# A recurrence with a quantised feed-forward: mask and identity from VectorE, setup and first exact step in another order

## The edit

Mask and identity are made on VectorE (a scan counts 1 to 32, a transpose turns it, a comparison gives the 32x32 identity, four copies put it into `ident`), and GpSimd's affine_select goes. ScalarE fills `select` and `ones` first. The load of h's weights goes behind two small loads. VectorE makes the first diagonal before the weights; the weights' whole parts have a semaphore of their own, so that grid products don't wait for the split parts. In step 0 VectorE also sums x's first 8 sequences (`fold_first_x`), and the order on all engines differs. A few semaphores and the memsets' order follow.

```diff
-        ZEROS = (3, 6)
+        ZEROS = (4, 7)
...
             sp.dma_start(w_rep[X][:, :, :], inp["wx_rep"]).then_inc(w_loaded[X], 16)
-            sp.dma_start(w_rep[H][:, :, :], inp["wh_rep"]).then_inc(w_loaded[H], 16)
             sp.dma_start(h_first[:, :], inp["cond_own"]).then_inc(loaded, 16)
             sp.dma_start(b_col[:, :], inp["b"]).then_inc(loaded, 16)
+            sp.dma_start(w_rep[H][:, :, :], inp["wh_rep"]).then_inc(w_loaded[H], 16)
...
             nc.gpsimd.memset(ident[:, :], 0.0).then_inc(ident_zero, 1)
-            pool.wait_ge(ident_zero, 1)
-            nc.gpsimd.affine_select(out=ident[:, :], in_=ident[:, :], compare_op=ALU.not_equal, fill=1.0,
-                                    base=0, pattern=[[-1, P]], channel_multiplier=1).then_inc(ident_ready, 1)
...
-            pool.wait_ge(x_ready, 4)
-            pool.wait_ge(quarters_ready, 1)
-            x_diagonal(1)
             for t in range(EXACT):
                 negate(X, t, 0)
+                if t == 0:
+                    pool.wait_ge(x_ready, 4)
                 pool.wait_ge(prefix_ready[H], PARTS * (t + 1))
                 negate(X, t, 1)
+                if t == 0:
+                    x_diagonal(1)
...
-            pe.wait_ge(weights_ready, 3)
             pe.wait_ge(ones_set, 1)
             pe.wait_ge(biases_ready, 2)
             pe.wait_ge(x_first_diag, 1)
-            for part in (x_grid, x_low):
-                for g in HALVES[0]:
-                    part(0, g)
-            pe.wait_ge(weights_ready, 6)
-            pe.wait_ge(plain_loaded, 16 * 5)
+            pe.wait_ge(whole_ready[X], 2)
+            for g in HALVES[0]:
+                x_grid(0, g)
...
                 if t == 0:
+                    pe.wait_ge(weights_ready, 3)
+                    for g in HALVES[0]:
+                        x_low(0, g)
                     pe.wait_ge(x_first_diag, 2)
                     for g in HALVES[1]:
                         x_grid(0, g)
-                side_work(t, 0)
+                    pe.wait_ge(whole_ready[H], 2)
+                if t:
+                    side_work(t, 0)
...
                 if t == 0:
                     for g in HALVES[1]:
                         x_low(0, g)
+                    pe.wait_ge(plain_loaded, 16 * 5)
+                    side_work(t, 0)
+                    pe.wait_ge(weights_ready, 6)
...
             act.wait_ge(units_set, 2)
+            nc.scalar.copy(select[:, :, :, :].rearrange("p e g k -> p (e g k)"),
+                           unit[:, 0:1].broadcast_to([P, 2 * G * P])).then_inc(zeroed, 1)
+            nc.scalar.copy(ones[:, :], unit[:, 1:2].broadcast_to([P, 512])).then_inc(ones_set, 1)
...
                     for g in HALVES[1]:
                         x_grid(0, g)
-                side_work(t, 0)
+                else:
+                    side_work(t, 0)
                 for g in range(G):
                     copy_grid(H, h_prod[:, g, :], g, t)
-                    fold_x(t, ROWS_BESIDE_GRID[g], ROWS_BESIDE_GRID[g + 1])
+                    if t:
+                        fold_x(t, ROWS_BESIDE_GRID[g], ROWS_BESIDE_GRID[g + 1])
                 if t == 0:
                     for g in HALVES[1]:
                         x_low(0, g)
-                    make_x_odd(0, 1)
+                    side_work(t, 0)
                 side_work(t, GRID_SLOT)
                 for i, half in enumerate(HALVES):
                     for g in half:
                         copy_low(H, h_prod[:, g, :], g, t)
                     negate(H, t, i)
+                if t == 0:
+                    make_x_odd(0, 1)
                 if more_x:
                     for g in HALVES[0]:
                         x_grid(t + 1, g)
-                fold_x(t, ROWS_BESIDE_GRID[-1], OWN // 2)
+                if t:
+                    fold_x(t, ROWS_BESIDE_GRID[-1], OWN // 2)
...
+            setup(v.memset(mask[:, :], 1.0))
+            settle()
+            setup(v.tensor_tensor_scan(count[:, :], mask[:, :], mask[:, :], 0.0, ALU.mult, ALU.add))
+            settle()
+            setup(v.transpose(count_turned[:, :], count[:, :]))
+            settle()
+            setup(v.tensor_tensor(mask[:, :], count[:, :], count_turned[:, :], ALU.is_equal))
+            dve.wait_ge(ident_zero, 1)
+            settle()
+            for q in range(G):
+                setup(v.tensor_copy(ident[K * q:K * q + K, K * q:K * q + K], mask[K * q:K * q + K, :]))
...
-            def weight_parts(c):
+            def whole_weights(c):
 
                 dve.wait_ge(w_loaded[c], 16)
                 setup(v.tensor_scalar(st_all[c][:, :, :], w_rep[c][:, :, :], -1.0, None, ALU.mult))
                 settle()
                 for q in (1, 2):
                     s = slice(K * q, K * q + K)
-                    setup(v.scalar_tensor_tensor(out=st_all[c][s], in0=w_rep[c][s], scalar=-1.0, in1=f(st_all[c][s]),
-                                                 op0=ALU.mult, op1=ALU.subtract))
-                settle()
-
+                    v.scalar_tensor_tensor(out=st_all[c][s], in0=w_rep[c][s], scalar=-1.0, in1=f(st_all[c][s]),
+                                           op0=ALU.mult, op1=ALU.subtract).then_inc(whole_ready[c], 1)
+
+            def weight_parts(c):
+
+                dve.wait_ge(whole_ready[c], 2)
                 dve.wait_ge(zeroed, ZEROS[c])
...
+            def fold_first_x():
+
+                dve.wait_ge(x_made_odd, 1)
+                dve.wait_ge(negated[X], 1)
+                v.tensor_reduce(sums[X][:, first_rows], links[X][:, first_rows, 0:CHAIN - 1], AX.X, ALU.add) \
+                    .then_inc(x_rows_summed, OWN // 2)
...
-            dve.wait_ge(x_loaded, 16)
-            input_pieces(slice(0, 1))
-            weight_parts(X)
-            weight_parts(H)
-            input_pieces(slice(1, EXACT))
-            dve.wait_ge(loaded, 32)
-            setup(v.tensor_scalar(h_first[:, :], h_first[:, :], 1.0 / COND_SCALE, None, ALU.mult))
-            dve.wait_ge(ident_ready, 1)
-            setup(v.tensor_reduce(mask[:, :], ident[:, :].rearrange("p (q k) -> p k q", k=K), AX.X, ALU.add))
-            settle()
-            dve.wait_ge(x_ready, 4)
-            spread(v, X, 0, f(x_piece[:, :, 0, first_rows]), first_rows).then_inc(x_first_diag, 1)
-            dve.wait_ge(zeroed, ZEROS[H] + 1)
+            dve.wait_ge(zeroed, 1)
             for part in range(2):
                 setup(v.tensor_copy(select[:, part].rearrange("p g (a q k) -> p g a q k", q=2, k=K)[:, :, :, part, :],
                                     ident[:, :].rearrange("p (g a k) -> p g a k", g=G, a=1)
                                     .broadcast_to([P, G, 2, K])))
+            dve.wait_ge(x_loaded, 16)
+            input_pieces(slice(0, 1))
+            dve.wait_ge(x_ready, 2)
+            spread(v, X, 0, f(x_piece[:, :, 0, first_rows]), first_rows).then_inc(x_first_diag, 1)
+            whole_weights(X)
+            dve.wait_ge(loaded, 32)
+            setup(v.tensor_scalar(h_first[:, :], h_first[:, :], 1.0 / COND_SCALE, None, ALU.mult))
             settle()
             split_state(h_first[:, :])
+            weight_parts(X)
             spread(v, X, 0, f(x_piece[:, :, 0, late_rows]), late_rows).then_inc(x_first_diag, 1)
-            dve.wait_ge(keep_ready, 1)
+            whole_weights(H)
             for t in range(EXACT):
-                prefix_sums(X, t, 0)
+                if t:
+                    prefix_sums(X, t, 0)
                 dve.wait_ge(quarters_ready, t + 1)
                 spread(v, H, t, h_quarters[:, :, first_rows], first_rows).then_inc(h_diag_ready, 1)
                 spread(v, H, t, h_quarters[:, :, late_rows], late_rows).then_inc(h_late_diag_ready, 1)
+                if t == 0:
+                    dve.wait_ge(keep_ready, 1)
+                    prefix_sums(X, 0, 0)
+                    weight_parts(H)
                 prefix_sums(X, t, 1)
+                if t == 0:
+                    input_pieces(slice(1, EXACT))
                 for i in range(PARTS):
                     prefix_sums(H, t, i)
+                if t == 0:
+                    fold_first_x()
                 early_side(t)
```

More of the change, by code:

```diff
@@ L160, in exact_and_plain @@
         mask = sb("mask", [P, K])
+        count, count_turned = sb("count", [P, K]), sb("count_turned", [P, K])
         select = sb("select", [P, 2, G, P], F32R)
@@ L204, in exact_and_plain @@
         raw_loaded = sem("raw_loaded")
-        ident_zero, ident_ready = sem("ident_zero"), sem("ident_ready")
+        ident_zero = sem("ident_zero")
         setup_done = sem("setup_done")
-        weights_ready = sem("weights_ready")
+        whole_ready, weights_ready = [sem("wx_whole_ready"), sem("wh_whole_ready")], sem("weights_ready")
         x_ready = sem("x_ready")
@@ L623, in _ @@
                                    unit[:, 0:1].broadcast_to([P, G * P])).then_inc(zeroed, 1)
[L624 to L628, removed]
+                if c == X:
```

(10 more changed lines are left out.)

## The program it belongs to

```python
def step(prev_h, xw_t):                 # x is [128, 32, 128], cond is [128, 128]
    next_h = jnp.tanh(xw_t + prev_h @ Wh)
    return (next_h, next_h)
xw = jnp.einsum('ntd,dh->nth', x, Wx) + b
_, hs = jax.lax.scan(step, cond, jnp.swapaxes(xw, 0, 1))     # 32 steps
t = act_qdq(hs)                         # 16 bits, one scale for the whole tensor
up, gate = act_qdq(t @ lpbq_dequant(w_up).T), act_qdq(t @ lpbq_dequant(w_gate).T)
gate = act_qdq(gate * fixed_qdq_u16(sigmoid(gate)))
return x + act_qdq(gate * up) @ lpbq_dequant(w_down).T
```

## The kernel as it stood

| | |
|---|---|
| median of 3 runs | 491.05 us (489.34 to 491.54) |
| the profiled execution's own time | 492.61 us |
| its span, slowest of 8 cores (484.7 to 490.8) | 490.8 us |
| busy: VectorE (DVE), ScalarE (ACT) | 425.4 us (87%), 388.9 us (79%) |
| busy: TensorE (PE), GpSimd (POOL) | 320.6 us (65%), 79.4 us (16%) |
| granted TensorE clock, mean of this core | 0.794 of full speed |

### Profiler output for the unedited kernel

How to read it: one execution, slowest core, us unless ns; L and a number is a source line. 1 busy time by engine, 2 the same in 40 slices (tenths; PEclk the granted TensorE clock), 3 DMA queues, 4 the chain that set the end, 5 groups by cost and what they waited for, 6 DMA issues and landing times. The chain is left out here.

```text
span 490.8 us, 4571 instructions; the slowest of 8 cores (484.7 to 490.8 us)
## 1 busy us (share of the span) xinstructions
PE 320.6 (65%) x1417; PEld 232.1 (47%) x1417; DVE 425.4 (87%) x653; ACT 388.9 (79%) x781; POOL 79.4 (16%) x48
## 2 busy tenths in 40 slices
PE   0582784783774585975875975956867913689923
PEld 0572773682663462562553552654543701456403
DVE  6886879889997998599899899899987876697996
ACT  5279669769789687998897898898698997674860
POOL 0063014013021242130140140140110110000000
PEclk9996587786985585995995996976797976576976
DMA  8300000000000000000000000000000000000000
GB/s 210 119 1 1 0 1 0 0 2 0 1 1 0 0 1 2 0 0 2 0 0 0 1 1 0 1 1 0 1 1 1 1 0 1 21 0 0 1 0 22
DMA packets 2041, 4.86 MB, mean 10 GB/s; under 512 B 480, under 2 KB 1120, under 8 KB 1888
## 3 DMA queue, kind: packets, MB, share of 16 engines
q1 hardware_dynamic: 2016, 4.56, 3.3%
HBM read 4.30 MB, written 0.26 MB: 9 GB/s over the span
## 5 line engine op out<-in xcount | busy, mean ns | idle before, releaser
L548 ACT ACTIVATE x_links<-x_links 128x383 f32<-128x383 f32 x176 | 89.9, 536 | 3.2 <-POOL x_links L343 3.2
L343 POOL TENSOR_SCALAR x_links<-x_links 128x1016 f32<-128x1016 f32 x22 | 39.6, 1799 | 276.8 <-DVE x_links L742 184.0
L752 DVE TENSOR_REDUCE h_sums<-h_links 128x8 f32<-128x3064 f32 x22 | 72.5, 3338 | 6.6 <-ACT h_links L535 6.5
L432 PE MATMUL side<-hs_all,wT 128*128 128x512 f32 x96 | 54.6, 690 | 28.3 <-ACT gate L581 26.8
L386 PE MATMUL x_prod<-x_diag,st_hh 128*128 128x256 f32 x88 | 40.2, 456 | 21.4 <-ACT x_grid_part L515 21.3
L742 DVE TENSOR_TENSOR_SCAN x_links<-keep,x_grid_part 128x1024 f32<-128x1024 f32 x22 | 50.9, 2314 | 2.5 <-ACT x_grid_part L515 2.5
L742 DVE TENSOR_TENSOR_SCAN h_links<-keep,h_grid_part 128x1024 f32<-128x1024 f32 x22 | 50.4, 2330 | 0.1
L522 ACT COPY x_links<-x_prod 128x512 f32<-128x512 f32 x44 | 37.6, 861 | 8.5 <-PE x_prod L386 7.6
L528 ACT ACTIVATE x_links<-x_links 128x512 int8<-128x512 uint8 x22 | 42.7, 1943 | 0.7
L372 PE MATMUL x_prod<-ones,bias_in 128*128 128x512 f32 x44 | 25.6, 582 | 26.0 <-DVE x_diag L263 17.7
L581 ACT ACTIVATE gate<-side,scale 128x512 f32<-128x512 f32 x48 | 33.1, 708 | 10.4 <-PE side L432 10.1
(11 more groups left out here) (187 smaller groups left out, 935.7 us busy)
## 6 DMA issues: line engine op xcount, KB each, us to landing
hs_all<-in_xT_all SPq DMA_DIRECT2D x1, 2048.0 KB, 11.0
gate<-in_w_ffn SPq DMA_DIRECT2D x1, 576.0 KB, 12.1
gate<-in_x_rep SPq DMA_DIRECT2D x1, 352.0 KB, 3.3
gate<-in_wx_rep SPq DMA_DIRECT2D x1, 256.0 KB, 5.5
gate<-in_wh_rep SPq DMA_DIRECT2D x1, 256.0 KB, 5.7
xT_own<-in_xT_own SPq DMA_DIRECT2D x1, 256.0 KB, 12.3
x_own<-in_x_own SPq DMA_DIRECT2D x1, 256.0 KB, 2.4
out<-x_own SPq DMA_DIRECT2D x2, 128.0 KB, 1.9
```

Source lines behind the costliest of these rows:

```text
L343: nc.gpsimd.tensor_scalar(minus_slots(c)[:, rows, 0:P - 1], prefix_slots(c)[:, rows, 0:P - 1], -1.0, 1.0, ALU.mult, ALU.mult).then_inc(neg ...
L432: nc.tensor.matmul(side[n % SIDE_BANKS][:, :], wT[:, j, m, :], token_chunk(c), start=True, stop=True).then_inc(y_ready, 1)
L548: nc.scalar.activation(row, row, ACT.Copy, accum_out=sums[X][:, n:n + 1]).then_inc(x_rows_summed, 1)
L752: return v.tensor_reduce(sums[H][:, rows], links[H][:, rows, 0:CHAIN - 1], AX.X, ALU.add)
```

## Timing with the edit

Faster: a run takes 1.5% less time than it did.

The kernel took 483.46 us, median of 4 runs (482.94 to 484.7), against 491.3 us for the kernel before, timed beside it. The ratio is 0.9849, 95% interval 0.9818 to 0.9881: 1.5% faster, or 7.8 us. Ratios compare fast executions only: one of the 13 of the kernel before that stood beside four of the experiments (498.74 us) and one of the 10 with mask and identity alone (496.3 us) ran in the chip's slower state, so they are in the medians but not in the ratios.

What follows compares the result with a forecast made beforehand. The setup and first exact step were taken as bound by one chain over the engines, not one engine's load. TensorE's 9 us earlier start, partly lost, left 8 us: 491.05 - 8 = 483 us, range 479.0 to 488.0.

Steps and rivals of the forecast that it cites:

- TensorE starts near 8.7 us: Setup: first diagonal before the weights, TensorE starting once whole x weights lie at 8.56 us; 8.7 instead of 17.71, 9 us sooner.
- The estimate of 1.4 us for mask and identity on VectorE: Setup: building mask and identity on VectorE takes 1.4 us of small operations, smallest rows there lasting 0.1 to 0.4 us.
- GpSimd's affine_select as a bound of the setup: Setup: GpSimd stood 10.73 us ahead of affine_select, bias blocks behind it, in one chain with the first diagonal and TensorE's start.
- late bias blocks: Setup: if only the bias blocks come late, the gain shrinks to about 4 us, still within the predicted range.
- 9 us at the start, some of it lost in queues, 8 us left: Step 0: of TensorE's 9 us earlier start some is lost in VectorE's queue and interleaving; add_bias at 42 to 43, 8 sooner.
- 38.7 by adding durations: Step 0: VectorE's h sums end near 38.7 us, against 47.3 before, found by adding durations.
- after about 35 us: Step 0: x_diagonal(1) follows both negations on GpSimd, so x_grid(1) and ScalarE's folds come after about 35 us.
- 16 rows from 44.28 us on, 4.1 us less: End of step 0: ScalarE sums 16 x rows at 0.51 us from 44.28; VectorE takes half, ScalarE has 4.1 us less.
- Everything moves by the same amount: Step 0 into step 1: add_bias, TensorE's start of step 1 (65.39 us before) and the time all move 8 us sooner.
- The way in which it could have ended slower: GpSimd's 10.73 us comes at negate(X) mid-step, making x sum and x_diagonal(1) late: about 494 us; chance of slower 0.05.
- Contention: Step 0: in the slower case, scans stretched by contention help make the new order cost more than it saves, about 494 us.

## Looking back

### Why the prediction was right in its number, and what its reasons missed

**The main cause.** The kernel became 7.8 us faster (491.3 to 483.46), and what did it is that ScalarE lost 8 row sums in the first exact step; the new order of the setup added nothing measurable to that. With VectorE's sum alone put into the kernel before, it took 483.23 us (ratio 0.9847, 0.9831 to 0.9862), the whole gain. Two things make it up. First, a wait: in the kernel before, one of these rows stood between ScalarE's copies of h's grid products and waited 3.20 us for GpSimd's negation, so that copies, negations and the folds (row sums) of the whole step came later. Putting the four early rows further back on ScalarE, with no work taken away, gave 487.3 us, and the biases of step 0 (`xw`) came 3.2 us sooner. Second, the work: 8 rows at 0.51 us, 4.1 us off ScalarE, which ended the step last. Between the kernel with the rows further back and the one with VectorE's sum, ScalarE's last row began 4.4 us sooner, and the beginning of step 1 (the time at which VectorE makes h's diagonal of step 1, median of the cores) moved by 4.0 us (61.2 to 57.2 us). VectorE sets that time itself in the second of these kernels, so that it took nearly the whole 4.1 us is in part chance. VectorE had the 3.3 us for the sum, since it stood 5.11 us before its h sums.

**TensorE starts near 8.7 us.** Right, 8.69 or 8.70 us on all eight cores. The three parts of that step were right too: the first diagonal at 5.56 us ahead of the weights, weights whole at 8.56 us, bias blocks at 1.65 us. The estimate of 1.4 us for mask and identity on VectorE was near: they stand from 0.80 to 2.51 us.

**GpSimd's affine_select as a bound of the setup.** The prediction told of the 10.73 us that GpSimd stood ahead of it in one chain with the rest. In the kernel before nobody waited for it: mask and identity on VectorE alone gave 490.59 us (ratio 0.999, 0.9973 to 1.0007). It only would have become a bound in the new order: with it put back there the kernel took 487.88 us, 4.4 us more. That leaves a gain of 3.1 us, where the prediction put it at about 4 for late bias blocks. Removing it gains nothing by itself and makes the early start possible.

**9 us at the start, some of it lost in queues, 8 us left.** The prediction took 9 us from TensorE's early start, let about 1 go, and came to 8. The number came out, the reason didn't: that the 8 us hold is partly luck. The new order alone, without VectorE's sum, was worth 4.8 us (486.18 against 490.98), and on top of the sum nothing that can be measured (483.46 against 483.23). Where the 9 us went is in the timelines. VectorE's splitting of h's weights and the large input pieces, before in the setup, now stand inside the step, so the h scans start only 1.6 us sooner than with the sum alone (25.42 against 27.03, slowest core of each). One of these moved rows, a weight piece of VectorE, took 2.00 us beside GpSimd's negation, where its neighbours took 0.39 and 0.42. VectorE's h sums ended at 39.64 us; the prediction had 38.7 by adding durations. x_diagonal(1), GpSimd's product for x in step 1, now comes after both negations. The prediction saw this and put ScalarE's part behind it after about 35 us; it began at 36.93. ScalarE waits 2.97 us there for x's products of step 1, its folds end later, near 43.2 us instead of 41.1, and its queue behind them (copies and the plain states, 43.2 to 56.8 us) lets TensorE begin step 1 late: VectorE then waits 2.66 us for h's state of step 1, which it doesn't with the sum alone. On the other cores this wait is 1.27 us or more. 0.8 us of the 2.66 is clock: TensorE's eight matmuls for that state took 1.85 us at a granted clock of 0.50 of full speed, where they took 1.04 us at 1.00 on the slowest cores of the kernel before and of the one with the sum alone. `xw` is 1.3 us sooner in the full change than with the sum alone (43.3 against 44.6, medians of the cores), and the beginning of step 1 is 0.9 us later (58.1 against 57.2).

**16 rows from 44.28 us on, 4.1 us less.** The prediction had ScalarE sum 16 rows from 44.28 us on and took 8 of them off, 4.1 us. This is the mis-sized step. From 44.28 us on there were 12 rows; the other 4 stood between 31.21 and 34.2 us, behind the 3.20 us of waiting. The count of all 16 gave the right 4.1 us of work but left the wait out, so the sum's worth was put at about half of what it has when it stands alone (7.8 us). Behind the early start the same sum was worth less than its 4.1 us of work, 2.7 us (486.18 to 483.46).

**Everything moves by the same amount.** The prediction let the biases of step 0, TensorE's start of step 1 and the time all move by 8 us. On the slowest core they moved by 7.4 (`xw`, 50.72 to 43.32), 8.6 (65.39 to 56.81) and 7.8 us; between the last two, 0.8 us went to the eight matmuls at the lower clock. The prediction was argued on the one core whose rows it read, the slowest. That core had its x weights at 6.70 us, after a wait of 1.98 us for the load, others at 4.57 to 6.84 us; its `xw` at 50.72 us was 1.5 us behind the median of the cores (49.2). So the gain at the median core was 5.9 us at `xw` and 6.5 us at the beginning of step 1 (64.6 to 58.1). Its late load was not all that set it apart: from ScalarE's last row sum to TensorE's first product of step 1 it took 15.3 us at a granted clock of 0.50 from 52 to 60 us, another core 13.7 us at 0.89 and 1.00. It was still the right core to read, as the metric is the slowest core: the latest core's h diagonal of step 1 moved from 66.47 to 58.79 us, 7.7 us, and the time by 7.8. In the kernel after all eight cores make step 0's h diagonal at 13.45 to 13.47 us, where they were spread over 21.72 to 23.79 us.

**The way in which it could have ended slower,** that GpSimd's 10.73 us would come at its first real instruction whatever that is, didn't happen: without affine_select, GpSimd's first negation started at 18.12 us, 0.1 us after the scan that it needs ended (15.73 + 2.29).

**Contention.** The prediction feared scans stretched by it. The late place of x_diagonal(1) costs ScalarE 2.97 us and saves VectorE a collision: h's two scans take 4.48 us in the kernel after, 5.98 in the kernel before. Put forward, ahead of GpSimd's wait for the h scans, x_diagonal(1) ran beside VectorE's h scans: the first scan took 2.3 us, GpSimd's product lasted 5.67 us instead of 3.66, and the second scan 5.67 instead of 2.27. That kernel took 482.7 us (ratio to before 0.9864, 0.9834 to 0.9895), no measurable difference to the full change. The numbers fit turns and not sharing: about 2.2 us of waiting (until the first scan ends) and 3.4 of work for GpSimd, then 3.4 of waiting and 2.27 of work for VectorE. The trace records only the two lengths; the split into waiting and work is an estimate from them. The Trainium skill, page "SBUF — State Buffer", section "SBUF: two separate sides", says this of the port pair that VectorE and GpSimd share: it is an exclusive lock, taken by a VectorE operation with two SBUF inputs against a GpSimd one that reads SBUF, and the other blocks for the whole instruction. The trace agrees with that rule, as the scan reads two operands in SBUF: the 5.67 us of each are its own work and the rest of the other's instruction.

What was only argued: that the moved weight and input work is what holds the h scans at 25.42 us is read from VectorE's queue, which has 0.2 us of waiting there; no kernel put it back alone. Why TensorE's clock was 0.50 on some cores and 1.00 on others ahead of step 1 no run shows; the 3.4 and 4.0 us by which the beginning of step 1 moved in two steps hold a part of it that wasn't taken out. No run shows either how much of ScalarE's wait of 3.20 us was a collision: the negation that it waited for took 3.56 us beside a scan of VectorE, and 1.95 and 1.57 us in the kernel after.

### What to carry to other kernels

Add up what the engine that ends the stage does, row by row, and look at each wait inside its queue: a small piece of work that waits for a third engine in the middle of a chain costs its wait as well as its length (here 3.2 us for pieces of 0.51 us), and moving it back is a one-line change. A start that comes 9 us sooner is worth only what the later queues let through, so try each part of a rearrangement alone: here one of them had the whole gain, and another, the mask and identity off GpSimd, was worth nothing in the old order and 4.4 us in the new one. Where cores differ in when their loads land, read the stage on the slowest core and on the median one, with the clock beside it.

### What the runs showed of the hardware

The program's one affine_select came after 9.0 to 11.9 us of idle time behind GpSimd's memsets, on all cores of the four kernels that have it, in both orders and with "issue" as the reason. Without it, GpSimd's memsets, first negations and first products had no such delay. It isn't the only instruction with one: in the kernel after, on the slowest core, GpSimd's first PARTITION_ALL_REDUCE came after 5.91 us of "issue", and the product right behind it after another 6.92 us, where the negations and products before and after had none. Which step of the engine takes that time no run here shows.
